# Four layer norms of a two-layer decoder split into halves and interleaved with the stages around them

### Which function is being tuned?

```python
def _layernorm(x, axis=-1, eps=1e-05):
    m = jnp.mean(x, axis=axis, keepdims=True)
    v = jnp.var(x, axis=axis, keepdims=True)
    return (x - m) / jnp.sqrt(v + eps)
...
    x = _layernorm(x + _L0_attn_ref(x, ...), axis=-1)              # norm 0: state space scan
    x = _layernorm(x + _L0_xattn_ref(x, ctx_768, ...), axis=-1)    # norm 1: cross attention, 4 heads
    x = _layernorm(x + _L0_ffn_ref(x, ...), axis=-1)               # norm 2: 8 experts, top 2, and a shared expert
    x = _layernorm(x + _L1_attn_ref(x, ...), axis=-1)              # norm 3: causal self attention, 16 heads
    x = _layernorm(x + _L1_xattn_ref(x, ctx_768, ...), axis=-1)    # norm 4: cross attention and a small MLP
    x = _layernorm(x + _L1_ffn_ref(x, ...), axis=-1)               # norm 5: feed-forward on 4-bit quantised values
    return x
```

### What was edited?

The helpers of the norm are cut into steps of one half each. In norms 1, 3 and 4 the projection of half 1 is interleaved with mean and variance of half 0; half 1's variance, root, inversion and scaling follow inside the next stage. In norm 2 the down products of the shared expert and the addition of the experts' rows are done by halves, and the norm of half 1 stands inside the query projection. The semaphore that gives the shared expert its first two pairs of banks is raised before the choice of experts and no longer after it. Norm 0 keeps its order. Norms 3 and 4 use the same helpers as norm 1 (their additions, and their ScalarE part, are left out here).

```diff
--- before.py
+++ after.py
@@ -107,47 +107,61 @@
...
-
+        def half(h):
+
+            return slice(h * HALF, (h + 1) * HALF)
+
+        def ln_mean_half(pe, q, h):
+
+            pe.wait_ge(ln_in, 2 * q + h + 1)
+            for k in range(KD):
+                last = pe.matmul(PS[:, h, 0:HALF], mean_w[:, :], R[:, k, half(h)], start=(k == 0), stop=(k == KD - 1))
+            last.then_inc(ln_mean, 1)
+
+        def ln_var_half(pe, q, h):
+
+            for k in range(KD):
+                pe.wait_ge(ln_sq, 2 * KD * q + h * KD + k + 1)
+                last = pe.matmul(PS[:, 2 + h, 0:HALF], mean_w[:, :], SQ[:, k, half(h)], start=(k == 0), stop=(k == KD - 1))
+            last.then_inc(ln_var, 1)
+
+        def ln_square(act, q, h):
+
+            for k in range(KD):
+                act.wait_ge(ln_cen, 2 * KD * q + h * KD + k + 1)
+                act.activation(SQ[:, k, half(h)], R[:, k, half(h)], ACT.Square).then_inc(ln_sq, 1)
+
+        def ln_root(act, q, h):
+
+            if h == 0:
+                act.activation(warm_c[:, 0:1], eps_c[:, 0:1], ACT.Sqrt)
+            act.wait_ge(ln_var, 2 * q + h + 1)
+            act.activation(RS[:, half(h)], PS[:, 2 + h, 0:HALF], ACT.Sqrt, bias=eps_c[:, 0:1]).then_inc(ln_std, 1)
+
+        def ln_centre(v, q, h):
+
+            v.wait_ge(ln_mean, 2 * q + h + 1)
+            for k in range(KD):
+                v.tensor_tensor(R[:, k, half(h)], R[:, k, half(h)], PS[:, h, 0:HALF], ALU.subtract).then_inc(ln_cen, 1)
+
+        def ln_invert(v, q, h):
+
+            v.wait_ge(ln_std, 2 * q + h + 1)
+            v.reciprocal(RS[:, half(h)], RS[:, half(h)]).then_inc(ln_inv, 1)
+
+        def ln_apply(v, q, h):
+
+            v.wait_ge(ln_inv, 2 * q + h + 1)
+            v.tensor_tensor(XT[:, :, half(h)], R[:, :, half(h)],
+                            RS[:, half(h)].unsqueeze(1).to_broadcast([P, KD, HALF]), ALU.mult).then_inc(ln_out, 1)
+
+        def projected(pe, q, block, m, h):
+
+            block(m, h)
+            if h == 1 and m == 1:
+                ln_mean_half(pe, q, 0)
+            if h == 1 and m == 2:
+                ln_var_half(pe, q, 0)
 
         XS = at(0, KD, T)
         DL = at(3200, KD, T)
...
@@ -835,17 +852,24 @@
 
             batches(pe, qk_tensor)
             pe.wait_ge(tv_free, B * 4 + 2)
+            def branch0(m, h):
+
+                for k in range(KD):
+                    last = pe.matmul(PS[:, 2 * m + h, 0:HALF], wo0[:, k, m * P:(m + 1) * P], CO[:, k, half(h)],
+                                     start=(k == 0), stop=(k == KD - 1))
+                last.then_inc(o_full, 1)
+
             for h in range(2):
                 for m in range(KD):
-                    for k in range(KD):
-                        last = pe.matmul(PS[:, 2 * m + h, 0:HALF], wo0[:, k, m * P:(m + 1) * P],
-                                         CO[:, k, h * HALF:(h + 1) * HALF], start=(k == 0), stop=(k == KD - 1))
-                    last.then_inc(o_full, 1)
-            ln_tensor(pe, 1)
+                    projected(pe, 1, branch0, m, h)
+            ln_mean_half(pe, 1, 1)
 
             pe.wait_ge(s_gw, 64)
-            pe.wait_ge(ln_out, 4)
             for b in range(B):
+                if b % 4 == 0:
+                    pe.wait_ge(ln_out, 3 + b // 4)
+                if b == 2:
+                    ln_var_half(pe, 1, 1)
                 for k in range(KD):
                     last = pe.matmul(PS[0:L, 4, b * E:(b + 1) * E], XT[:, k, b * L:(b + 1) * L], gw[:, k, :],
                                      start=(k == 0), stop=(k == KD - 1))
@@ -936,18 +960,22 @@
 
             blocks_of_slots(pe, block_tensor)
             pe.wait_ge(y_ev, NBLK)
-            for m in range(KD):
-                pe.wait_ge(ck_low, NBLK * CHUNKS + FM + m + 1)
-                for h in range(2):
+            for h in range(2):
+                for m in range(KD):
+                    if h == 0:
+                        pe.wait_ge(ck_low, NBLK * CHUNKS + FM + m + 1)
                     split_product(PS[:, 2 * m + h, 0:HALF], lambda k: CH[m][:, k, :], lambda k: CL[m][:, k, :],
                                   lambda k: HHH[h][:, k, :], lambda k: HHL[h][:, k, :], FM, stop=False).then_inc(dn_full, 1)
-            for b in range(B):
-                pe.wait_ge(xb_low, NBLK + b + 1)
-                for m in range(KD):
-                    last = pe.matmul(PS[:, 2 * m + b // 4, (b % 4) * L:(b % 4 + 1) * L], YT[b % 4][:, m * P:(m + 1) * P],
-                                     ident[0:L, 0:L], start=False, stop=(b % 4 == 3))
-                last.then_inc(dn_full, 1)
-            ln_tensor(pe, 2)
+                    if h == 1 and m == 0:
+                        ln_mean_half(pe, 2, 0)
+                    if h == 1 and m == 2:
+                        ln_var_half(pe, 2, 0)
+                for b in range(4 * h, 4 * h + 4):
+                    pe.wait_ge(xb_low, NBLK + b + 1)
+                    for m in range(KD):
+                        last = pe.matmul(PS[:, 2 * m + h, (b % 4) * L:(b % 4 + 1) * L], YT[b % 4][:, m * P:(m + 1) * P],
+                                         ident[0:L, 0:L], start=False, stop=(b % 4 == 3))
+                    last.then_inc(dn_full, 1)
 
             pe.wait_ge(s_wd, 64)
             for which, (w, raw) in enumerate(((wq1, QS), (wk1, R))):
@@ -956,6 +984,11 @@
                 for h in range(2):
                     pe.wait_ge(ln_out, 5 + h)
                     for m in range(KD):
+                        if which == 0 and h == 0:
+                            if m == 1:
+                                ln_mean_half(pe, 2, 1)
+                            if m == 3:
+                                ln_var_half(pe, 2, 1)
                         for k in range(KD):
                             last = pe.matmul(PS[:, 2 * m + h, 0:HALF], w[:, k, m * P:(m + 1) * P],
                                              XT[:, k, h * HALF:(h + 1) * HALF], start=(k == 0), stop=(k == KD - 1))
@@ -1008,17 +1041,23 @@
 
             batches3(pe, attn1_tensor)
             pe.wait_ge(ot_free, B + 1)
+            def branch1(m, h):
+
+                for k in range(KD):
+                    last = pe.matmul(PS[:, 2 * m + h, 0:HALF], wo1[:, k, m * P:(m + 1) * P], AO[:, k, half(h)],
+                                     start=(k == 0), stop=(k == KD - 1))
+                last.then_inc(o_full, 1)
+
             for h in range(2):
                 for m in range(KD):
-                    for k in range(KD):
-                        last = pe.matmul(PS[:, 2 * m + h, 0:HALF], wo1[:, k, m * P:(m + 1) * P],
-                                         AO[:, k, h * HALF:(h + 1) * HALF], start=(k == 0), stop=(k == KD - 1))
-                    last.then_inc(o_full, 1)
-            ln_tensor(pe, 3)
+                    projected(pe, 3, branch1, m, h)
+            ln_mean_half(pe, 3, 1)
             pe.wait_ge(s_wx, 64)
-            pe.wait_ge(ln_out, 8)
             for h in range(2):
+                pe.wait_ge(ln_out, 7 + h)
                 for m in range(KD):
+                    if h == 0 and m == 2:
+                        ln_var_half(pe, 3, 1)
                     for k in range(KD):
                         last = pe.matmul(PS[:, 2 * m + h, 0:HALF], xqw[:, k, m * P:(m + 1) * P],
                                          XT[:, k, h * HALF:(h + 1) * HALF], start=(k == 0), stop=(k == KD - 1))
@@ -1135,8 +1178,12 @@
                     for k in range(KD):
                         last = pe.transpose(PS[:, 6, k * P:(k + 1) * P], XB[1 - e][:, k, :], ident[:, :])
                     last.then_inc(xk_full, 1)
+                    if isinstance(a, int) and a == 0:
+                        ln_var_half(pe, 4, 1)
                 if g is not None:
                     pe.wait_ge(xq_read, g + 1)
+                    if isinstance(g, int) and g == 0:
+                        pe.wait_ge(ln_std, 10)
                     for p, (c0, n) in enumerate(PARTS):
                         wait(pe, gu_free, g * 3 + p - 2 if not isinstance(g, int) or g else 0)
                         for w, view in enumerate((WGv, WUv)):
@@ -1277,7 +1327,9 @@
                                    ACT.Copy).then_inc(tv_free, 1)
 
             batches(act, qk_scalar)
-            ln_scalar(act, 1)
+            ln_square(act, 1, 0)
+            ln_root(act, 1, 0)
+            ln_square(act, 1, 1)
             act.wait_ge(s_zero, 16)
 
@@ -1308,6 +1360,8 @@
 
             for h in range(2):
                 part = slice(h * HALF, (h + 1) * HALF)
+                if h:
+                    ln_root(act, 1, 1)
                 act.wait_ge(ln_out, 3 + h)
                 act.activation(XH[:, :, part], XT[:, :, part], ACT.Copy).then_inc(x_high, 1)
             shared_up_high(0)
@@ -1370,7 +1424,9 @@
             for b in range(B):
                 act.wait_ge(s_g[b % 4], 32 * (b // 4 + 1))
                 act.activation(G[b % 4][0], G[b % 4][0], ACT.Identity, scale=W12[:, 0, b:b + 1]).then_inc(y_ev, 1)
```

(128 more changed lines are left out.)

4 lines of the change are left out of this document (removed).

### Where does the old version spend its time?

One profiled execution on the slowest core, in us unless ns is written; L12 is line 12 of the kernel. 1 busy time (PEld: TensorE's weight loads), 2 busy tenths in 40 slices (PEclk: granted clock), 3 DMA queues, 4 the chain that ended last, 5 costly groups with the idle time before them and its releaser, 6 DMA issues.

```text
span 2232.2 us, 27522 instructions
## 1 busy us (share of the span) xinstructions
PE 2006.1 (90%) x9777; PEld 1347.5 (60%) x9777; DVE 1527.9 (68%) x2021; ACT 896.9 (40%) x1434; POOL 179.5 (8%) x198
## 2 busy tenths in 40 slices
PE   5899999999999879899999998899799999979986
PEld 3444444455656559777777784386488885534443
DVE  2899999877676743799999934383477770156674
ACT  2543443322112123688888822132266662111221
POOL 0222222211110101100000020000100000000000
PEclk9999999999999979999999999967899999979998
DMA  5566666462323312899999940001675520300000
GB/s 185 175 206 188 195 184 196 113 248 88 126 83 101 125 48 70 296 363 358 360 359 359 357 137 1 1 0 39 213 229 171 162 78 1 155 0 5 10 5 11
DMA packets 122973, 334.91 MB, mean 150 GB/s; under 512 B 31960, under 2 KB 61388, under 8 KB 105356
## 3 DMA queue, kind: packets, MB, share of 16 engines
q1 hardware_dynamic: 114540, 309.98, 40.2%
q0 software_dynamic: 8352, 23.87, 3.3%
HBM read 270.88 MB, written 62.92 MB: 150 GB/s over the span
## 4 chain that ended last, share of the span: by engine, by line
PE 67%; DVE 13%; issue 11%; ACT 5%; DMA 2%; POOL 1%; SPq 1%; DVEq 0%; ACTq 0%
PE PS L1144 6%; PE PS L906 6%; PE PS L815 5%; PE PS L826 4%; PE PS L929 4%; PE PS L1161 3%; PE PS L1037 3%; PE PS L910 3%; DVE ARENA L1672 3%; DVE ARENA L1656 2%; PE PS L1116 2%; PE PS L960 2%; PE PS L1123 2%; PE PS L1049 2%; PE PS L1005 2%
## 5 line engine op out<-in xcount | busy, mean ns | idle before, releaser
L1842 DVE TENSOR_TENSOR SPLIT<-REST,SPLIT 128x1024 fp32r<-128x1024 f32 x244 | 295.1, 1224 | 31.8 <-ACT SPLIT L1301 19.0
L1301 ACT ACTIVATE SPLIT<-REST 128x1024 fp32r<-128x1024 f32 x244 | 256.1, 1059 | 60.0 <-PE PS L933 37.2
L906 PE MATMUL PS<-SPLIT 128*128 128x512 f32 x640 | 172.7, 392 | 1.5 <-issue 1.5
L1433 ACT ACTIVATE SQ<-PS,ARENA 100x722 f32<-100x722 f32 x128 | 110.5, 864 | 70.4 <-DVE ARENA L2039 70.1
L1144 PE MATMUL PS<-ARENA 128*128 128x512 f32 (+1 forms) x336 | 138.1, 572 | 0.7 <-ACT ARENA L1491 0.7
L2039 DVE TENSOR_REDUCE ARENA<-PS 100x1 f32<-100x722 f32 x128 | 115.9, 905 | 32.2 <-PE PS L1037 31.4
L906 PEld LDWEIGHTS PS<-SPLIT 128*128 128x128 f32 x640 | 121.1, 189 | 27.0 <-issue 1.8
L768 PE MATMUL PS<-ARENA,ident 128*128 128x400 f32 x256 | 105.0, 535 | 35.8 <-DVE ARENA L1672 35.7
L1037 PE MATMUL PS<-SPLIT 128*100 128x362 f32 x512 | 119.9, 358 | 17.0 <-ACT SQ L1433 8.7
L1665 DVE TENSOR_TENSOR_SCAN ARENA<-ARENA 128x800 f32<-128x800 f32 x64 | 128.2, 2004 | 7.1 <-DVE ARENA L1662 0.5
L749 PE MATMUL PS<-ARENA 128*128 128x512 f32 (+1 forms) x288 | 132.5, 599 | 0.0
(11 more groups left out here) (293 smaller groups left out, 3679.7 us busy)
## 6 DMA issues: line engine op xcount, KB each, us to landing
REST<-in_wcr SPq DMA_DIRECT2D x120, 1024.0 KB, 5.6
ARENA<-bc_rows SPq DMA_DIRECT2D x32, 800.0 KB, 5.7
split_keys<-SPLIT SPq DMA_DIRECT2D x256, 90.2 KB, 4.1
SPLIT<-split_keys SPq DMA_DIRECT2D x8, 2888.0 KB, 10.3
ARENA<-in_ctxT SPq DMA_DIRECT2D x16, 1083.0 KB, 10.3
ARENA<-values SPq DMA_DIRECT2D x8, 1280.0 KB
values<-SQ SPq DMA_DIRECT2D x35, 256.0 KB, 4.7
ARENA<-in_wf POOLq DMA_DIRECT2D x33, 256.0 KB, 3.3
```

The lines of the kernel that those rows point to most:

```text
L906: pe.matmul(PS[:, 2 * fh + w, :], XBK[e][part][:, n, :], CHW[slot][:, w, :], start=(n == 0 and part == 0), stop=False)
L1301: act.activation(CHW[c % 4].rearrange("p j o -> p (j o)"), CR[slot][:, c % 2 * CW:(c % 2 + 1) * CW], ACT.Copy).then_inc(ck_high, 1)
L1842: v.tensor_tensor(CLW[c % 4].rearrange("p j o -> p (j o)"), CR[slot][:, c % 2 * CW:(c % 2 + 1) * CW], CHW[c % 4].rearrange("p j o -> p (j ...
```

### How long did it take before?

| | before |
|---|---|
| median of three runs | 2241.02 us |
| the profiled execution | 2233.82 us, its span 2232.2 us |
| PE busy | 2006.1 us (90%) |
| DVE busy | 1527.9 us (68%) |
| ACT busy | 896.9 us (40%) |
| POOL busy | 179.5 us (8%) |
| granted TensorE clock, mean | 0.951 |
| chain that ended last | PE 67%, DVE 13%, issue 11%, ACT 5%, DMA 2% |

### What did the forecast say?

The prediction took TensorE to bound the kernel, idle at the four changed norms. Gains of 10, 1.5, 8.5 and 6.5 us sum to 26.5 us: 2241.0 - 26.5 = 2214.5, say 2214 us, range 2203 to 2227.

### What happened to the run time?

The kernel now needs 1.1% less time.

The changed kernel takes 2216.69 us (median of four runs, 2212.99 to 2217.63); the kernel before, run beside it, 2239.82 us (four runs, 2238.56 to 2244.86). The ratio is 0.9889 with a 95% interval of 0.9870 to 0.9909, which is 23.1 us less by the medians. The profiled execution took 2217.63 us.

A forecast was written before the change was run, and what follows sets the result against it.

The forecast's parts named there:

- TensorE idle at the four norms, no work removed: TensorE bounds the kernel but idles 8.3, 3.9, 8.3 and 12.9 us at norms 1 to 4; no arithmetic is removed.
- Norm 1, counted as 10 us: Projection 1 to the shared expert: halved norm and early bank release win 10 us; 14 if the clock stays up.
- The wait of TensorE for half 1's chain that remains: At norm 1, half 1's subtract, squares, root, inversion and scaling should still leave some 5 us idle.
- hiding the choice: At norm 1, freeing the banks early hides the choice of experts before the shared expert, about 6 us.
- a case for which the prediction had allowed 5 us in all: At norm 1's gate products, the granted clock falls again; the gain is then 5 us.
- Norm 2, counted as 1.5 us: Half 1's chain outlasts half 0's query products by 2.4 of the 3.9 us idle, so 1.5 us are won.
- Norm 3, counted as 8.5 us: Nearly all idle time goes; query stores come about 10 us earlier but meet loads starting some 3 us later; 8.5 us.
- Norm 4, counted as 6.5 us: Quantising the first tile stays exposed, behind half 1's subtraction and squares; half of the idle time is won, 6.5 us.
- The way to a slower kernel: the clock falls where it was 1.00: At norm 2, shorter waits drop the clock to 0.50; query and shared products each lose some 10 us; about 2250 us.

### Why was the prediction right in its sum, and which terms were off?

**What it rested on: TensorE idle at the four norms, no work removed.** In the main this holds. The kernel before was profiled twice. TensorE's busy time stayed (2005.8 us in the second profile of the kernel before, 2006.5 us after), its idle time fell by 18.6 us between these two profiles, and the time fell by 23.1 us of medians, where 26.5 us were forecast. The main cause is that the wait of TensorE for the norms' chains on VectorE and ScalarE, and at norm 1 for the choice of experts, is filled with products. Four stretches of TensorE's work hold the norms: projection 1 to the first expert product, the shared expert's first down product to the first rotation product, projection 3 to the first cross-attention scores, and the MLP's second product to the second tile's first gate product. Against the second profile of the kernel before they shrank by 10.6, 2.8, 3.5 and 6.5 us, 23.4 us together. Of these, 16.7 us are idle time; the other 6.7 us are the same products in less time, at a higher granted clock, of which the prediction had spoken as a gain at norm 1 alone. Parts were also put back one at a time (a norm whole: both halves again taken through each step, and the next stage behind both). Releasing the shared expert's PSUM banks only behind the choice of experts cost 6.6 us of medians (2223.3 us), norm 1 whole with this late release 7.0 us (2223.7), norm 4 whole 6.8 us (2223.5), and norm 2 whole 2.5 us (2219.2, inside the intervals). Norm 3 was not put back alone; its gain is read from the traces.

**Norm 1, counted as 10 us.** In the trace it was 10.6 us; putting all of it back cost 7.0 us of medians, so that the whole 10.6 us reach the end is not shown. The wait of TensorE for half 1's chain that remains was put at some 5 us and was 4.86 us; hiding the choice was put at about 6 us and was worth 6.6 us. The halves themselves bring 4.0 us in the trace. The clock did fall again in this wait, a case for which the prediction had allowed 5 us in all: the last half of the gate products took 5.50 us for 32 of them, where the first two groups took 1.50 us for 16 each. This allowance was too low: before, all 64 gate products ran at a clock of 0.50, in 10.8 us; now the first half of them is through before the clock falls. So the 10 us were met in the case that had been priced at 5 us, which is in part luck.

**Norm 2, counted as 1.5 us, with 2.4 us of waiting left.** 2.54 us of waiting were left, and the stretch shrank by 2.8 us against the second profile, 1.4 us of it idle time (and by 1.4 us in all against the first, whose clock had not fallen there).

**Norm 3, counted as 8.5 us.** This term was mis-sized: it was 3.5 us (3.9 against the first profile). The mechanism had been named, queries stored and read back and meeting loads that start later, but priced at 1.5 us. The loads were expected to start 3 us later and started 5.3 us later (29.5 against 24.2 us after the start of projection 3). The stores went out 8.9 us earlier and then took 13.9 us in place of 8.8. So the idle time that went ahead of the query products came back behind them: TensorE waited 13.01 us for the scores in place of 6.74, and the idle time of the stretch fell by 0.8 us only; the rest of the 3.5 us is the higher clock of its products. With the second batch's values and the MLP's weights moved behind the stores, these took 8.8 us and the attention started 4.7 us earlier. That kernel still took 2224.4 us, because the other half of the queries then waited behind the moved loads and TensorE stood 10.2 us for the second batch. So the missing 5 us are a price of the transfers in this stage, and moving these two loads only passes it on. The Trainium skill ("DMA: Bandwidth & Descriptors", section "Two DMAs through the same engine are not ordered") says that within one queue of a DMA engine descriptors start in order, though they are pipelined. The 13.9 and 8.8 us of the same stores, with the loads ahead of them and without, agree with that.

**Norm 4, counted as 6.5 us.** 6.5 us against the second profile, 6.6 us against the kernel with norm 4 whole: half of the 12.9 us that stood idle at the norm, since quantising the first tile stays in front of the first gate product (3.15 us of the wait). Two other profiles of the changed code with norm 4 halved have 89.2 and 89.3 us in this stretch in place of 91.2 us, behind a first product of the MLP that took 1.2 to 1.4 us longer, so single profiles are good to some 2 us here.

**The way to a slower kernel: the clock falls where it was 1.00.** It did not happen at norm 2 (1.00 from the first down product to the first rotation product), but it did behind it: the self-attention's key projection took 2.9 us longer and the value products 1.5 us longer. This took 4.4 us against both profiles of the kernel before. It came with norm 2 whole too, so halving norm 2 is not its cause.

**What stays open.** What sets the lower clock in the key projection: seen in all six profiles of the changed kernel and its variants, and in neither of the two of the kernel before. And 5 us of the 23.1: the two nearest profiles differ by 17.9 us in span (2233.9 and 2216.0), since both profiled executions of the kernel before (2233.8 and 2235.6 us) were quicker than any of its timed ones (2237.0 to 2244.9 us). If its timed runs had the drop of 4.4 us as well, the accounts would meet; no trace shows that. So the near agreement of 23.4 us at the norms with 23.1 us of medians is no proof of the account: the 4.4 us lost behind norm 2 stand between them.

### What carries over to other kernels?

A reduction that joins two stages (a norm) left TensorE idle here for 3.9 to 12.9 us of its chain of small operations; cut by halves of the tokens, the chain of half 0 went into the products of half 1, and what remained exposed could be counted row by row from the trace (2.4 us counted and 2.54 measured at norm 2, 5 and 4.86 at norm 1). A semaphore that is raised late only because of where it stands in an engine's program can be worth more than the reordering (6.6 against 4.0 us at norm 1, by the trace). Where the next stage starts with a store and a reload, an earlier store is worth only what the transfers in flight at that time allow (8.9 us earlier at norm 3, and 3.8 us of it left when the queries were read back): look at which loads are triggered by the same event. A trace that shows less idle time in one place should be summed over the whole stretch: at norm 3 the wait had mostly moved.

### What did the runs show of the hardware that was not expected?

- Stages with the same instructions differ by several us between executions through the granted clock alone: the self-attention took 91.0 us at a mean clock of 0.61 in the first profile of the kernel before, and 94.6 us at 0.57 in the second, with 14.0 us idle in both (busy 77.0 and 80.6 us).
- A gap of 3.58 us in TensorE's work (VectorE's rotation) ahead of the self-attention's key projection was followed by a clock of 1.00 throughout in both profiles of the kernel before, and by a mean of 0.88 in the changed kernel. The length of the gap alone does not decide it.
- Four stores of 400 KB took 8.8 us, from the first issue to the reload behind them, when they were issued with a DMA share of 0.00, and 13.9 us when issued with it at 1.04; the last 4 us of that (1588 to 1592 us) ran at a share of only 0.13 to 0.14.
